# GpSimd's gathers and roots in another order, with the plan's places moved to suit, in a two-layer gated cross-attention kernel

## The chip, the cores and the metric

One core of a Trainium2 chip. The metric is device time in microseconds of one execution, median of the runs; lower is better.

## The reference, cut to what matters

x has 32 batches of 128 tokens of width 128. Four parts follow each other, each added to x with a gate:

```
x = x + tanh(g_xattn[0]) * cross_attention_16_heads(layernorm(x), ctx)      # L0
x = x + tanh(g_ffn[0])   * experts(layernorm(x))                            # L0, 8 experts, top 2, 128 -> 512 -> 128
x = x + tanh(g_xattn[1]) * softmax((n Wq + bq)(ctx Wk + bk)^T / sqrt(128)) (ctx Wv + bv)   # L1, n = layernorm(x)
x = x + tanh(g_ffn[1])   * mlp(layernorm(x))                                # L1, fake-quantised weights with LoRA, 128 -> 512 -> 128, gelu
```

layernorm takes mean and variance of each token's row and divides by the root of variance plus 1e-5. The experts' weights of a token are a softmax over its two best router logits. All is float32.

## The kernel before

**Stages.** x stays in SBUF as x_sb, 128 partitions (tokens) x 32 batches x 128. Up to about 534 us the first attention runs and the tokens are routed: each token's row is scattered to a place in a DRAM table (slot_rows) by its expert. Then comes `rest()`, which this change touches. It works on 23 tiles of 512 slots each for the experts, then for each of 8 groups of 4 batches: gather the two expert outputs of each token and add them to x, second attention, MLP.

**Places.** The order is written out by a planner, class `Plan` (L105 to L162). The work is cut into jobs (`JOBS`): tiles 0 to 22 at positions 0 to 22, the MLPs of the groups at `MLP_AT`, the others are empty (None). Each position has four places (s = 4p + c, c = 0 to 3, 160 in all), and TensorE, ScalarE and VectorE each loop over all places in the same order. At place s TensorE does `down(s)`, `up(s + 3)`, turns the next job's rows at c = 2 (`turn`, into the one buffer turn_ps), turns back a tile's result at c = 1, and then the steps of the plan for that place. An engine takes its work strictly in this order and waits with semaphores. A tile's place has three matmuls up (high and low parts, L1427 to L1429) and three down (L1449 to L1451), an MLP's one up (L1434) and four narrow ones down (L1460).

**Steps of a group g**, each with its place in a table of the plan: `gather` (GpSimd, L1808), `stat` (VectorE adds the second output to x, L1786, and takes statistics, L1714 and L1717), `norm` (VectorE, L1722, needs GpSimd's root a_root), `turn` (TensorE L1415, ScalarE copies to q1), `scores` (TensorE L1546, VectorE maximum L1790, ScalarE exponential L1629), `prob` (TensorE transposes the exponentials L1552, ScalarE copies), `out` (TensorE L1558, VectorE adds to x, L1778, and takes the MLP's statistics), `mlp_norm` (VectorE L1722, needs GpSimd's m_root). `add_mlp` (L1671) adds the MLP's result one position behind the job, and SyncE stores the group. With the plan of before the places are, for g = 0, 1, 2, 3, 7: stat 72, 81, 90, 99, 135; norm 74, 83, 92, 101, 137; turn 77, 87, 95, 104, 139; out 86, 95, 103, 112, 144; mlp_norm 88, 96, 104, 116, 149. On VectorE, within one place, norm comes first, then mlp_norm, the split of a tile's hidden values, results, out, stat and scores.

**GpSimd** (L1802 to L1847) has no positions of its own, only an order worked out from them. Group g is gathered by eight indirect DMAs: four of the first output with an add into x_sb (L1818, semaphore y_first[g]) and four of the second into y_second (L1821, two buffers). Ahead of a group's first gather it waits for the tiles with that group's outputs to be stored (`tiles_before`: 15 for groups 0 to 3, then 17, 19, 21, 23) and for the statistics of group g-2, which free the y_second buffer. `root(g, ...)` (L1823 to L1826) waits for a group's statistics (a_var or m_var), adds epsilon and takes the power -1/2. In order, before: gather 0, attention root 0, gather 1, attention root 1, gather 2 (with its four firsts ahead of its four seconds), MLP root 0, attention root 2, gather 3, MLP root 1, and so on.

**Small work between.** `fold(i)` (L1493 to L1516): 16 products that make the second attention's keys (i < 8, L1507) and values (L1511) from ctx_one, each read out of the shared bank att_ps by ScalarE one place later (t_key_out, t_val_out). fold(0) waits for ctx_one (ctx_back). `lora(0)`, `lora(1)` (L1481 to L1491, same bank) make the LoRA parts of the MLP's weights, which VectorE uses in `prepare(t)` (lora_used). Places are in `FOLDS`, `LORA` and `FIRST_PREPARED`.

**SyncE** (L1849 to L1905) issues loads of w and xs for tile n + 4 when tile n is done, stores of its result, and `fill()`, eight copies that blank the tail of each expert's rows, ahead of load 7 of x. Before the loop over jobs it issues the first eight loads, then ctx_one (1.44 MB) and its row of ones, the MLP's weights (quant), and nine small loads.

Of the kernel before, what the change touches and what calls it, by code (L numbers as in the profile page):

```python
# [12 lines left out]
P = 128  # L13
BATCH, TOK, DIM = 32, 128, 128
# [6 lines left out]
GB = 4  # L21
# [68 lines left out]
def flat(ap):  # L90

    return ap.rearrange("p a b -> p (a b)")
# [6 lines left out]
def tiles_before(g):  # L99

    return EARLY + max(EXPERTS, 2 * (g + 1))

class Plan:  # L105

    MLP_AT = (24, 26, 28, 31, 33, 35, 36, 39)
    JOBS = [("tile", j) for j in range(TILES)] + [None] * (MLP_AT[-1] + 1 - TILES)
# [4 lines left out]
    GATHER_EVERY, GATHERED = 9, 8  # L114
    FIRST_PREPARED, LORA = 11, {(13, 1): 0, (17, 0): 1}
    RANK, POS, TOTAL, OPENED, START, LIES, ROWS, TABLE = 0, 1, 5, 6, 9, 10, 13, 14
    FOLDS = {s: i for i, s in enumerate([*range(15, 52, 3), 59, 62, 65])}

    def __init__(self):
        self.gather, self.stat, self.norm, self.turn, self.scores, self.prob, self.out, self.mlp_norm = ({} for _ in range(8))  # L120
        for g in range(GROUPS):
# [52 lines left out]
def network(nc, d, x, out, keep):  # L174
# [1144 lines left out]
    def rest():  # L1319

        with ExitStack() as ctx:
# [70 lines left out]
            with nc.Block() as block:  # L1392
                @block.tensor
                def _(pe):
# [99 lines left out]
                    def fold(i):  # L1494
# [26 lines left out]
                    for s in range(PLAN.POSITIONS):  # L1521
# [20 lines left out]
                        for g in PLAN.groups(PLAN.scores, s):  # L1542
                            pe.wait_ge(lora_used, 2)
# [256 lines left out]
                def _(pool):  # L1800
# [7 lines left out]

                    def gather(g, n, b):

                        if n == 0 and b == 0:
                            for i in range(2):
                                pool.wait_ge(y_stored[i], 16 * ((tiles_before(g) + 1 - i) // 2))
                            if g > 1:
                                pool.wait_ge(a_var, g - 1)
# [22 lines left out]
                    for s in range(PLAN.POSITIONS):  # L1838
                        for g in PLAN.groups(PLAN.out, s):
                            root(g, m_mv, m_veps, m_rstd, m_var, m_root)  # L1840
                        for g in PLAN.groups(PLAN.stat, s):
                            root(g, a_mv, a_veps, a_rstd, a_var, a_root)
                        for g in range(GROUPS):
                            if PLAN.gather[g] <= s < PLAN.gather[g] + GB:
                                for i in range(2):
                                    k = 2 * (s - PLAN.gather[g]) + i
                                    gather(g, k // GB, k % GB)  # L1847

                @block.sync  # L1849
                def _(sp):  # L1850
# [25 lines left out]
                    for j in range(BUFS):  # L1876
                        load_x(j)
                        load_w(j)
                    sp.dma_start(ctx_one[0:CDIM, :, :], d["ctxT"].rearrange("c (b t) -> c b t", b=BATCH)).then_inc(ctx_back, 16)
                    sp.dma_start(flat(ctx_one[CDIM:CDIM + 1, :, :]), ones[0:BATCH * CTX // P, :]).then_inc(ctx_back, 16)  # L1880
                    sp.dma_start(quant[:, 0, :], d["w_fcT"]).then_inc(quant_in, 16)
                    sp.dma_start(quant[:, 1, :].rearrange("p (c d) -> p c d", c=FCH),
                                 d["w_pjT"].rearrange("(c p) d -> p c d", p=P)).then_inc(quant_in, 16)
                    for out_, in_ in smalls:
                        sp.dma_start(out_, in_).then_inc(small_in, 16)
                    for job in PLAN.JOBS:
                        kind, n = job or (None, None)
                        if kind == "tile":
# [11 lines left out]
                            if n + BUFS == EARLY - 1:  # L1900
                                fill()
                        if kind == "mlp":
                            sp.wait_ge(x_done, n + 1)
                            sp.dma_start(out.rearrange("b t d -> t b d")[:, batches(n), :], x[:, batches(n), :]).then_inc(stored, 16)
# [46 lines left out]
```

## Time and profile before

| | us |
|---|---|
| runs, median of 3 | 882.81 (878.34 to 887.95) |
| the profiled execution's own time | 884.07 |
| its span | 882.1 |
| TensorE busy in it | 778.1 |
| VectorE, ScalarE, GpSimd busy | 629.4, 526.9, 405.4 |
| mean granted clock of TensorE | 0.95 |

The profile is of one execution. Its span goes from the first to the last instruction; the execution took 2.0 us more. All times below are us from the start of the span. `rest()` begins at 534; its tiles are done at about 741.

### The profile page before, as it was taken

Reading aid. Unit: us, or ns where it says so; the run is one execution under the profiler, and the core shown is the slowest. Engines: PE = TensorE matmul, PEld = TensorE weight load, DVE = VectorE, ACT = ScalarE, POOL = GpSimd, SP = SyncE. Lnnn points to the kernel's source line nnn. Section 1 sums busy time; section 2 is a strip of 40 time slices with the busy share of each in tenths; the row PEclk is TensorE's granted clock in tenths of the full one; section 3 lists DMA queues with packets and bytes.
Section 4 is the critical chain, followed back from the end, with each engine's and each line's share of the span. In section 5 each row is a group of like instructions: output and inputs, shape, how many; then the busy total and the mean of one; then the engine's idle time right before and its main releaser. Section 6 shows DMA issues by size and latency. Waiting matters only on the chain. (4 is left out here: it accounts for less than half of the span.)

```text
span 882.1 us, 14037 instructions
## 1 busy us (share of the span) xinstructions
PE 778.1 (88%) x4417; PEld 644.5 (73%) x4417; DVE 629.4 (71%) x1902; ACT 526.9 (60%) x952; POOL 405.4 (46%) x638
## 2 busy tenths in 40 slices
PE   4979999999999999999999984988999977766786
PEld 4769888888888789788888873766888755554554
DVE  3778989889889888898888873864677875433432
ACT  0746676666666667666666653765777675354341
POOL 0025446657566557565666471400001556666510
PEclk8979999999999999999999996998999998996789
DMA  7623014224233233243331106976666732222101
GB/s 177 182 58 113 28 52 128 82 62 142 77 108 104 72 123 93 55 140 86 104 101 42 51 24 250 254 217 217 215 200 211 219 104 64 43 42 43 32 17 36
DMA packets 47456, 96.26 MB, mean 109 GB/s; under 512 B 13828, under 2 KB 29767, under 8 KB 42471
## 3 DMA queue, kind: packets, MB, share of 16 engines
q1 hardware_dynamic: 39511, 86.88, 33.0%
q0 software_dynamic: 7680, 8.43, 4.3%
q8 instruction: 36, 0.59, 0.3%
q14 instruction: 37, 0.30, 0.1%
q10 hardware_dynamic: 192, 0.06, 0.0%
HBM read 73.51 MB, written 46.52 MB: 136 GB/s over the span
## 5 line engine op out<-in xcount | busy, mean ns | idle before, releaser
L1184 POOL TENSOR_TENSOR prob<-expd,inv 128x464 f32<-128x464 f32 (+1 forms) x256 | 144.8, 585 | 171.3 <-DVE inv L1077 160.1
L913 PEld LDWEIGHTS acc<-vals,probT 120*128 120x128 f32 x1024 | 134.4, 192 | 7.4 <-issue 0.9
L913 PE MATMUL acc<-vals,probT 120*128 120x128 f32 x1024 | 135.4, 275 | 0.7 <-issue 0.7
L985 ACT ACTIVATE vals<-val_ps 116x512 f32<-116x512 f32 x128 | 76.4, 597 | 83.9 <-PE val_ps L861 83.8
L1067 DVE TENSOR_TENSOR keys_lo<-key_ps,keys_hi 128x464 fp32r<-128x464 f32 x123 | 78.1, 635 | 39.2 <-ACT keys_hi L1008 34.1
L1014 ACT ACTIVATE expd<-shifted 128x480 f32<-128x480 f32 x128 | 77.0, 602 | 34.5 <-DVE shifted L1087 34.5
L1087 DVE TENSOR_TENSOR shifted<-score_ps,top 128x464 f32<-128x464 f32 (+1 forms) x256 | 92.5, 403 | 4.3
L868 PE MATMUL probT_ps<-ident,prob 128*120 128x128 f32 x512 | 79.9, 278 | 17.4 <-POOL prob L1184 15.9
L1083 DVE TENSOR_REDUCE top<-score_ps 128x4 f32<-128x464 f32 (+1 forms) x256 | 87.7, 384 | 6.8 <-PE score_ps L861 6.5
L980 ACT ACTIVATE probT<-probT_ps 120x512 f32<-120x512 f32 x128 | 76.3, 596 | 26.9 <-PE probT_ps L868 26.5
L1074 DVE TENSOR_REDUCE total<-expd 128x4 f32<-128x464 f32 (+1 forms) x256 | 89.8, 392 | 3.3 <-ACT expd L1014 2.0
L1584 ACT ACTIVATE hid<-hid_ps,w 128x512 f32<-128x512 f32 x92 | 63.2, 688 | 46.3 <-PE hid_ps L1429 42.4
L1654 DVE TENSOR_TENSOR hid_lo<-hid,hid_hi 128x512 fp32r<-128x512 f32 x92 | 63.4, 694 | 36.8 <-ACT hid_hi L1586 34.9
L868 PEld LDWEIGHTS probT_ps<-ident,prob 128*120 128x120 f32 x512 | 56.7, 139 | 26.0 <-POOL prob L1184 25.1
L1818 POOL DMA_INDIRECT x_sb<-slot_outputs,slot_of_token x32 | 51.4, 1606 | 52.3 <-DMA slot_outputs<-yo 43.7
L1008 ACT ACTIVATE keys_hi<-key_ps 128x464 fp32r<-128x464 f32 x123 | 68.3, 555 | 9.3 <-PE key_ps L861 6.9
L838 POOL DMA_INDIRECT slot_rows<-route_x,pos_u x64 | 66.1, 1033 | 11.8 <-issue 11.8
L859 PE MATMUL score_ps<-keys_hi,xnT_hi 128*128 128x480 f32 x128 | 59.6, 466 | 0.4 <-DVE keys_lo L1067 0.4
L859 PE MATMUL key_ps<-ctx_hi,a_hi 96*128 96x464 f32 x123 | 49.6, 404 | 3.1 <-PEq L271 2.6
L859 PE MATMUL val_ps<-b_hi,ctxg_hi 96*120 96x512 f32 x128 | 51.0, 398 | 0.0
L861 PE MATMUL val_ps<-b_hi,ctxg_lo 96*120 96x512 f32 x128 | 50.8, 397 | 0.0
L1449 PE MATMUL y_ps<-hid_hi,w 128*128 128x512 f32 x92 | 44.7, 486 | 6.5 <-DVE hid_lo L1654 6.5
(325 smaller groups left out, 1768.5 us busy)
## 6 DMA issues: line engine op xcount, KB each, us to landing
w<-expert_rows SPq DMA_DIRECT2D x23, 1026.5 KB, 5.3
slot_outputs<-in_x SPq DMA_DIRECT2D x96, 211.0 KB
expert_rows<-expert_split SPq DMA_DIRECT2D x16, 512.0 KB, 3.7
xs<-slot_rows SPq DMA_DIRECT2D x23, 258.0 KB, 3.4
slot_outputs<-yo SPq DMA_DIRECT2D x23, 256.0 KB, 2.0
slot_rows<-in_x SPq DMA_DIRECT2D x15, 258.0 KB, 3.3
vals<-vipa_scratch SPq DMA_DIRECT2D x128, 8.0 KB
expert_in<-in_w1T SPq DMA_DIRECT2D x8, 256.0 KB, 2.8
```

The source lines that it names most:

```text
L859: nc.tensor.matmul(out, a[0], b[0], start=True, stop=False)
L868: mm = nc.tensor.transpose(probT_ps[0:CTX, h * TOK:(h + 1) * TOK], prob[s % 2][:, h, :], ident[:, :])
L913: mm = nc.tensor.matmul(acc[:, b * DIM:(b + 1) * DIM], probT[:, h * TOK:(h + 1) * TOK], vals[s % 2][:, h * DIM:(h + 1) * DIM], start=(s == ...
L980: nc.scalar.activation(probT[:, :], probT_ps[0:CTX, :], ACT.Copy).then_inc(probT_ready, 1)
L985: nc.scalar.activation(vals[u % 2][0:ORG, :], val_ps[0:ORG, :], ACT.Copy).then_inc(vals_ready, 1)
L1008: nc.scalar.activation(keys_hi[q % 2][:, :, h, 0:ORG], key_bank(s)[:, 0:GB * ORG].rearrange("p (b k) -> p b k", b=GB), ACT.Copy).then_inc( ...
L1014: nc.scalar.activation(expd[u % 2][:, :, :], shifted[u % 2][:, :, :], ACT.Exp).then_inc(exp_ready, 1)
L1067: nc.vector.tensor_tensor(keys_lo[q % 2][:, :, h, 0:ORG], (key_ps if s == 0 and g else key_bank(s - 1))[:, 0:GB * ORG].rearrange("p (b k) ...
L1074: op = nc.vector.tensor_reduce(total[:, u % 2, seg, :], part, AX.X, ALU.add)
L1083: op = nc.vector.tensor_reduce(top[:, u % 2, seg, :], part, AX.X, ALU.max)
L1087: op = nc.vector.tensor_tensor(out, part, bcast(top[:, u % 2, seg, :], n), ALU.subtract)
L1184: op = nc.gpsimd.tensor_tensor(out, part, bcast(inv[:, u % 2, seg, :], n), ALU.mult)
```

## The change

It rewrites GpSimd's loop and moves places in the plan. GpSimd: the four gathers of the second output of group g+1 are issued ahead of the attention root of g, the four of the first output behind it, with the MLP root of g-1 between the second and the third of them. Plan: stat one place later (`GATHERED` 9), norm three places behind stat (was 2), the turn one place behind norm + 1 for groups 0 to 4 (was 2); MLP jobs at 25, 27, 29, 31, 34, 35, 37, 39; folds from place 22 in place of 15, the last at 77; LoRA and the preparation of weights one position later. The places are now, for g = 0, 1, 2, 3, 7: stat 73, 82, 91, 100, 136; norm 76, 85, 94, 103, 139; turn 79, 87, 96, 105, 140; out 87, 95, 104, 114, 146; mlp_norm 92, 100, 108, 116, 149. The number of positions stays 40. The waits of TensorE on t_val_out and lora_used follow the new order in the bank. SyncE: ctx_one is loaded behind load 7 of x, quant and the small loads behind load 8.

```diff
 class Plan:
-    MLP_AT = (24, 26, 28, 31, 33, 35, 36, 39)
-    JOBS = [("tile", j) for j in range(TILES)] + [None] * (MLP_AT[-1] + 1 - TILES)
+    MLP_AT, TILE_AT = (25, 27, 29, 31, 34, 35, 37, 39), (*range(23), )
+    JOBS = [None] * (MLP_AT[-1] + 1)
+    for j, p in enumerate(TILE_AT):
+        JOBS[p] = ("tile", j)
...
-    GATHER_EVERY, GATHERED = 9, 8
-    FIRST_PREPARED, LORA = 11, {(13, 1): 0, (17, 0): 1}
+    GATHER_EVERY, GATHERED = 9, 9
+    FIRST_PREPARED, LORA = 12, {(14, 1): 0, (18, 0): 1}
...
-    FOLDS = {s: i for i, s in enumerate([*range(15, 52, 3), 59, 62, 65])}
+    FOLDS = {s: i for i, s in enumerate([*range(22, 56, 3), 62, 65, 68, 77])}
...
-            self.norm[g] = self.stat[g] + 2
+            self.norm[g] = self.stat[g] + 3
             wide = int(g < 5)
-            self.turn[g] = self.clear_of(2, self.norm[g] + 1 + 2 * wide)
+            self.turn[g] = self.clear_of(2, self.norm[g] + 1 + 1 * wide)
...
 TensorE: lora(0)
-                            pe.wait_ge(t_val_out, 5)
+                            pe.wait_ge(t_val_out, 4)
 TensorE: lora(1)
-                            pe.wait_ge(t_val_out, GROUPS)
+                            pe.wait_ge(t_val_out, GROUPS - 1)
 TensorE: fold(i)
-                        if i == GROUPS + 5:
+                        if i == GROUPS + 4:
                             pe.wait_ge(lora_used, 1)
+                        if i == GROUPS + 7:
+                            pe.wait_ge(lora_used, 2)
 TensorE: scores of group g
-                            pe.wait_ge(lora_used, 2)
+                            pe.wait_ge(t_val_out, GROUPS)
...
 GpSimd
+                    def stored_and_free(g):
+                        for i in range(2):
+                            pool.wait_ge(y_stored[i], 16 * ((tiles_before(g) + 1 - i) // 2))
+                        if g > 1:
+                            pool.wait_ge(a_var, g - 1)
+
                     def gather(g, n, b):
-                        if n == 0 and b == 0:
...
...
-                    for s in range(PLAN.POSITIONS):
-                        for g in PLAN.groups(PLAN.out, s):
-                            root(g, m_mv, m_veps, m_rstd, m_var, m_root)
-                        for g in PLAN.groups(PLAN.stat, s):
-                            root(g, a_mv, a_veps, a_rstd, a_var, a_root)
-                        for g in range(GROUPS):
-                            if PLAN.gather[g] <= s < PLAN.gather[g] + GB:
-                                for i in range(2):
-                                    k = 2 * (s - PLAN.gather[g]) + i
-                                    gather(g, k // GB, k % GB)
+                    def gather_second(g):
+                        stored_and_free(g)
+                        for b in range(GB):
+                            gather(g, 1, b)
...
+                    gather_second(0)
+                    for b in range(GB):
+                        gather(0, 0, b)
+                    for g in range(GROUPS):
+                        ahead = g + 1 < GROUPS
+                        if ahead:
+                            gather_second(g + 1)
+                        attention_root(g)
+                        for b in range(GB):
+                            if b == GB // 2 and g:
+                                mlp_root(g - 1)
+                            if ahead:
+                                gather(g + 1, 0, b)
+                    mlp_root(GROUPS - 1)
...
 SyncE: from behind the first four load_x and load_w into the loop over PLAN.JOBS
+                            if n + BUFS == EARLY:
+                                sp.dma_start(ctx_one[0:CDIM, :, :], ...).then_inc(ctx_back, 16)
+                                sp.dma_start(flat(ctx_one[CDIM:CDIM + 1, :, :]), ...).then_inc(ctx_back, 16)
+                            if n + BUFS == EARLY + 1:
+                                sp.dma_start(quant[:, 0, :], d["w_fcT"]).then_inc(quant_in, 16)
+                                sp.dma_start(quant[:, 1, :]..., ...).then_inc(quant_in, 16)
+                                for out_, in_ in smalls:
+                                    sp.dma_start(out_, in_).then_inc(small_in, 16)
```

## Rows read from the trace of the kernel before

**Rows 1.** The chain that ended last, by line, from the page.
```profile
POOL x_sb L1818 4%; POOL y_second L1821 2%; PE y_ps L1449 2%; PE hid_ps L1434 2%; PE y_ps L1450 2%; PE hid_ps L1429 2%; PE y_ps L1451 2%; PE hid_ps L1428 2%; PE hid_ps L1427 2%; PE turn_ps L1415 2%; PE y_ps L1460 1%; DVE xn L1722 1%; POOL a_rstd L1826 1%; DVE a_stats L1714 1%; PE att_ps L1511 1%
```

**Rows 2.** Busy time in windows: us from the start, window, each engine, TensorE's clock, DMA share, GB/s.
```profile
679.00:720.00 41.00, 36.55 (x191) 29.14 (x190) 30.58 (x61) 29.78 (x53) 22.94 (x18) 1.00 0.66 187
742.00:762.00 20.00, 14.46 (x75) 10.96 (x76) 8.65 (x38) 9.58 (x21) 12.94 (x13) 0.84 0.24 50
```

**Rows 3.** Waits from 679 us on: in total, times, longest.
```profile
PE turn_ps L1415 <- DVE xn L1722: 36.4, 9, 6.4
POOL a_veps L1825 <- DVE a_mv L1717: 31.8, 8, 7.6
...
DVE xn L1722 <- POOL m_rstd L1826: 22.6, 6, 6.1
```

**Rows 4.** Timeline of VectorE, turns 1 to 3: start, us, what, idle before.
```profile
721.27 0.38 DVE L1717 BATCH_NORM_AGGREGATE a_mv<-a_stats 128x2 f32<-128x6 f32 x4
...
742.31 0.38 DVE L1717 BATCH_NORM_AGGREGATE a_mv<-a_stats 128x2 f32<-128x6 f32 x4
...
758.04 1.11 DVE L1722 TENSOR_SCALAR xn<-x_sb,m_mv,m_rstd 128x128 f32<-128x128 f32 x4 [6.06 <-POOL m_rstd L1826]
...
759.63 0.68 DVE L1786 TENSOR_TENSOR x_sb<-x_sb,y_second 128x512 f32<-128x512 f32 x1
...
761.26 0.38 DVE L1717 BATCH_NORM_AGGREGATE a_mv<-a_stats 128x2 f32<-128x6 f32 x4
```

**Rows 5.** Timeline of VectorE, the end.
```profile
842.73 0.38 DVE L1717 BATCH_NORM_AGGREGATE a_mv<-a_stats 128x2 f32<-128x6 f32 x4
...
862.25 1.12 DVE L1778 SCALAR_TENSOR_TENSOR x_sb<-out_ps,inv,x_sb 128x128 f32<-128x128 f32 x4 [6.41 <-PE out_ps L1558]
...
864.31 0.38 DVE L1717 BATCH_NORM_AGGREGATE m_mv<-m_stats 128x2 f32<-128x6 f32 x4
```

**Rows 6.** Timeline of GpSimd, one turn.
```profile
742.78 0.23 POOL L1825 TENSOR_SCALAR a_veps<-a_mv 128x4 f32<-128x4 f32 x1 [4.92 <-DVE a_mv L1717]
...
744.30 1.67 POOL L1818 DMA_INDIRECT x_sb<-slot_outputs,slot_of_token  x1 [0.18 <-issue]
...
751.83 0.99 POOL L1821 DMA_INDIRECT y_second<-slot_outputs,slot_of_token  x1 [0.30 <-issue]
...
756.61 0.26 POOL L1825 TENSOR_SCALAR m_veps<-m_mv 128x4 f32<-128x4 f32 x1
...
761.73 0.23 POOL L1825 TENSOR_SCALAR a_veps<-a_mv 128x4 f32<-128x4 f32 x1 [3.73 <-DVE a_mv L1717]
```

**Rows 7.** DMA issues: size, median us to landing.
```profile
ctx_one<-in_ctxT SPq DMA_DIRECT2D x1, 1440.0 KB, 14.8
...
x_sb<-slot_outputs,slot_of_token POOLq DMA_INDIRECT x32, 3.4
```

**Rows 8.** Timeline of TensorE at tile 7's turn and at place 87.
```profile
599.04 1.08 PE L1415 MATMUL turn_ps<-ident,xs 128*128 128x128 f32 x4 [5.87 <-DMA xs<-slot_rows]
...
728.86 0.48 PE L1449 MATMUL y_ps<-hid_hi,w 128*128 128x512 f32 x1
```

**Rows 9.** The chain in order of time: a value fold and the second LoRA product.
```profile
670.29 0.88 PE att_ps L1511 x8
...
687.17 1.08 PE att_ps L1490 x8
```

**Rows 10.** Timeline of SyncE: start, us of issue, what.
```profile
548.60 3.81 SPq L1885 DMA_DIRECT2D b_row<-in_b_proj  x4
...
593.43 0.35 SPq L1862 DMA_DIRECT2D xs<-slot_rows  x1
...
604.73 0.34 SPq L1858 DMA_DIRECT2D w<-expert_rows  x1
```

**Rows 11.** Busy time in one more window, as rows 2.
```profile
595.00:600.00 5.00, 0.95 (x5) 0.99 (x6) 0.09 (x1) 0.00 (x0) 0.00 (x0) 0.58 1.00 336
```

**Rows 12.** All gathers into x: duration ns min/median/max.
```profile
L1818 POOL DMA_INDIRECT x_sb<-slot_outputs,slot_of_token x32: 1535/1558/1850, 679.7 to 831.7; - x32
```

More of the change, by code:

```diff
@@ L1807, in own @@
                         pool.wait_ge(p_own2, taken.next(p_own2))
-                    def gather(g, n, b):
-                        if n == 0 and b == 0:
-                            for i in range(2):
-                                pool.wait_ge(y_stored[i], 16 * ((tiles_before(g) + 1 - i) // 2))
-                            if g > 1:
-                                pool.wait_ge(a_var, g - 1)
+                    def stored_and_free(g):
[3 more added lines that the diff above has]
+                            pool.wait_ge(a_var, g - 1)
+                    def gather(g, n, b):
                         rows = bass.IndirectOffsetOnAxis(ap=slot_of[:, g, n * GB + b:n * GB + b + 1], axis=0)
@@ L1836, in _, with attention_root, mlp_root @@
                     nc.gpsimd.partition_all_reduce(most_all[:, :], most[:, :], P, bass.bass_isa.ReduceOp.max).then_inc(all_ok, 1)
-                    for s in range(PLAN.POSITIONS):
-                        for g in PLAN.groups(PLAN.out, s):
-                            root(g, m_mv, m_veps, m_rstd, m_var, m_root)
-                        for g in PLAN.groups(PLAN.stat, s):
-                            root(g, a_mv, a_veps, a_rstd, a_var, a_root)
-                        for g in range(GROUPS):
-                            if PLAN.gather[g] <= s < PLAN.gather[g] + GB:
-                                for i in range(2):
-                                    k = 2 * (s - PLAN.gather[g]) + i
-                                    gather(g, k // GB, k % GB)
+                    def gather_second(g):
+                        stored_and_free(g)
+                        for b in range(GB):
+                            gather(g, 1, b)
+                    def attention_root(g):
+                        root(g, a_mv, a_veps, a_rstd, a_var, a_root)
+                    def mlp_root(g):
+                        root(g, m_mv, m_veps, m_rstd, m_var, m_root)
+                    gather_second(0)
[12 more added lines that the diff above has]
+                    mlp_root(GROUPS - 1)
                 @block.sync
@@ L1878, in _ @@
                         load_w(j)
[L1879 to L1885, printed above, removed]
                     for job in PLAN.JOBS:
@@ L1901, in _ @@
                                 fill()
+                            if n + BUFS == EARLY:
+                                sp.dma_start(ctx_one[0:CDIM, :, :], d["ctxT"].rearrange("c (b t) -> c b t", b=BATCH)).then_inc(ctx_back, 16)
+                                sp.dma_start(flat(ctx_one[CDIM:CDIM + 1, :, :]), ones[0:BATCH * CTX // P, :]).then_inc(ctx_back, 16)
+                            if n + BUFS == EARLY + 1:
+                                sp.dma_start(quant[:, 0, :], d["w_fcT"]).then_inc(quant_in, 16)
+                                sp.dma_start(quant[:, 1, :].rearrange("p (c d) -> p c d", c=FCH),
+                                             d["w_pjT"].rearrange("(c p) d -> p c d", p=P)).then_inc(quant_in, 16)
+                                for out_, in_ in smalls:
+                                    sp.dma_start(out_, in_).then_inc(small_in, 16)
                         if kind == "mlp":
```

## The prediction

> **What bounds the kernel now.** I read the chain that ended last, then windows of busy time, then the waits of the last 200 us, then GpSimd's and VectorE's timelines there, last the stretch around 599 us. In the chain the costliest single line is GpSimd's gather of the first expert output into x, which is no arithmetic [rows 1]. The windows say where: from 679 to 720 us TensorE is busy 36.6 of 41 us, bound by the tiles; from 742 to 762 it is busy 14.5 of 20 [rows 2]. From 679 on TensorE waits 36.4 us for normalised rows, VectorE 22.6 us for the MLP root and GpSimd 31.8 us for the attention statistics [rows 3]: a loop in which each waits for the next.
>
> I call t(g) the end of group g's attention statistics on VectorE: t(1) = 721.7, t(2) = 742.7, t(3) = 761.6 [rows 4], t(7) = 843.1 [rows 5]: 121.4 us for six turns, 20.2 each. In GpSimd's timeline a turn is: attention root at 742.78, first gather at 744.30 (1.52 us), eight gathers to 756.61 (12.31 us), the MLP root of the group before, and nothing until the next statistics at 761.73 [rows 6]. That MLP root reaches VectorE at 758.04 after 6.06 us of idling, and only then come the next statistics [rows 4]. The loop is roots, gathers and VectorE's work in a row, though the gathers need neither.
>
> **GpSimd's order.** Nothing is added or taken: 64 gathers and 16 roots stay. New is that the four second-output gathers of g+1 stand ahead of the attention root of g, and the MLP root of g-1 after two of the four first-output gathers. A turn of GpSimd's own work is 12.31 for the gathers and 1.52 for each root [rows 6], 15.4 us. Behind the last first-output gather come its landing, 3.4 us from issue [rows 7], and the add with statistics, 2.0 us (759.63 to 761.6) [rows 4], 5.4 us; beside them stand that gather's own 1.9 us (744.30 to 751.83 is four) and four second-output gathers, 4.8 us (751.83 to 756.61) [rows 6], 6.7 us. So data and statistics hide behind gathers and GpSimd is the bound, if VectorE comes to its place in time. The two waits that the gathers keep (stored tiles, and statistics of g-2 for the second-output buffer) lie a turn back by then.
>
> **The MLP root in the middle** is a new wait: GpSimd stops there until the MLP statistics of g-1 are ready, with two gathers behind it and behind these the statistics of g+1. I walked the plan's new places in order (statistics, norm, turn, output, MLP norm: 91, 94, 96, 104, 108 for group 2; 100, 103, 105, 114, 116 for group 3). From t(g): root 1.5, normalisation 1.3, then output and MLP statistics of g-1, 2.4 (862.25 to 864.7 in the row [rows 5]): ready at t+5.2. GpSimd comes there at t + 1.5 + 3.8 = t+5.3. They meet; up to 0.8 us is lost, and I take 16.0 a turn (ends: 15.4, nothing lost, and 20.2, as now). The turn from 6 to 7 is longer, since group 6's output stands ahead of group 7's statistics on VectorE, and its scores' maximum behind MLP 5's normalisation: root 1.5, two gathers 3.8, root 1.5, normalisation 1.1, an estimated 6 for maximum, exponentials, transpose and output product, 2.4 and 2.0 for the two statistics, 18 us (ends 15.4 and 21.6, the attention chain of group 7 by itself, 843.1 to 864.7 [rows 5]).
>
> **The first turn** is still paced by tiles. Group 0's output and MLP statistics stand at place 87, five behind group 1's statistics (82), and tiles go on until 91. TensorE came to place 87 at 728.86 [rows 8]. To it I add 4.2 us of the next part, and fold 15 and the second LoRA product, which now lie between 72 and 87, 0.88 + 1.08 [rows 9]; I take off 2 us in which VectorE waited for roots that have a place more now. So 733, MLP statistics at 738, the root until 739.5, two gathers with landing until 745, t(2) = 747 (742.7 before). The MLP jobs at 25 to 37 in place of 24 to 36 cost nothing: TensorE has gaps there [rows 2], and the last job stays at 39; without gaps they would cost up to the four places of a job.
>
> **The loads moved on SyncE.** Before, ctx_one, quant and nine small loads come right behind the first eight loads; now they wait behind load 7 of x, issued at 593.43 [rows 10]. Fold 0 (place 22, before 15) stands on TensorE behind tile 7's turn, which waits for x until 599.04 [rows 8]. ctx_one took 14.8 us to land in a full queue [rows 7]. At the 336 GB/s of 595 to 600 [rows 11] its 1.44 MB take 4 to 5 us behind load 7 of w: landing at 603.5 (ends 600 and 593.9 + 14.8 = 608.7), a stall of 3.5 us (0 to 8.6) with all of TensorE's queue behind it. Folds 0 to 2 lay in time ahead of 599 that TensorE idles anyway, 5.87 us [rows 8]; two folds more and one LoRA product less now lie in busy time until place 72, 2 x 0.88 - 1.08 = 0.7 us [rows 9]. Together 4.2 us. The eleven issues behind load 8 take SyncE at most 0.95 us each [rows 10], until about 609; load 9 of w, at 604.73 before [rows 10], would wait for its tile until 608 anyway, and three tiles are buffered: 0 (1 to 3 without that cover). The shifted waits on t_val_out and lora_used keep some two places' distance: 0, at most 1 us each.
>
> **The sum.** t(2) 747, four turns of 16.0 give t(6) = 811, 18 more t(7) = 829. Behind it stood 39.0 us, 21.6 of attention and 17.4 from the MLP statistics to the end [rows 5]. The 21.6 held MLP 5 and 6 ahead of the scores; MLP 5 now starts earlier against it and MLP 6 stands behind the output, so I count 2.8 for root and norm, 1.2 behind the rest of MLP 5, and 11.5 for the attention: 15.5. Tail 33 (ends 31 and 39). Span 862 against 882.1. The profiled execution took 884.07, 2.0 beside its span: 864; the median of the runs, 882.81, lies 1.3 below it: 863.
>
> **A rule against it.** The first-output gathers took 1535 to 1850 ns, median 1558 [rows 12], while VectorE had work in most of their time: what VectorE costs a gather is at most 0.3 us, and the sum has 0 for it. The Trainium skill (SBUF — State Buffer, section "SBUF: two separate sides") says that GpSimd can't write a DMA's descriptors while VectorE holds the port pair that they share, and this change lays more gathers beside VectorE's statistics and normalisations.
>
> **Rivals.**
> (a) TensorE becomes the bound. For: 14.46 us busy in a turn of 20 [rows 2] leave 1.5 in one of 16, and it takes its work in order. Against: the clock there is 0.84, and fewer gaps make it warmer. A turn of 17.8 gives 5 x 1.8 = 9 more, 872.
> (b) Gathers slowed by VectorE: at the row's maximum 8 x 0.3 = 2.4 us a turn, 12 in five, 875. Against: the spread is this small in the tile stage too, where VectorE is busiest. This is the mechanism of the skill's page.
> (c) ctx_one lands at its late end, and that goes through: 5 us, 868.
> (d) Given back: later statistics, norms and MLP jobs hold VectorE until a turn is 20 again: 747 + 100 + 33 + 2 - 1.3 = 881.
> (e) Slower. The MLP root between the gathers closes a longer loop: where the output isn't ready when GpSimd comes to it, the statistics wait for two gathers, these for the root, the root for the output, and this for scores of the same turn. That chain alone took 21.6 [rows 5]; with root and gathers, part overlapped, 24 a turn give 747 + 120 + 33 + 1 = 901. It decides from turns of 20.4 on, (882 - 33 - 747)/5. Against: the output of g-1 stands ahead of turn g on TensorE, so it is there before.
>
> **Chances.** Forecast 0.55 (own range 855 to 870), (a) 0.15, (b) 0.05, (c) 0.08, (d) 0.08, (e) 0.09. A measurement of this kernel tells about 1% from no change: 874 and 892. Faster are forecast, (a) and (c), 0.78; the same (b) and (d), 0.13; slower (e), 0.09. The range goes from 849 (no stall, turns of 15.4) to 878, beyond (b).
>
> **What would show it.** Right: TensorE waits for ctx_one from 600 to some 604; t(2) at 745 to 749, later than before; t(2) to t(6) 16 apart, with GpSimd nearly without idle time there; t(7) near 829 and 33 us before the end. Wrong: over 2 us of idling ahead of the MLP roots in later turns (e); VectorE waiting for landings; TensorE busy through without waits for xn (a); ctx_one landing past 606 (c). The forecast itself falls if a turn is over 18.5 us.

## The result, and the profile after

| | before | after |
|---|---|---|
| runs, median | 883.50 us (878.34 to 887.95, 4 runs) | 872.84 us (868.40 to 878.22, 4 runs) |
| ratio, 95% interval | 1 | 0.9891 (0.9851 to 0.9931) |
| span of the profiled execution | 882.1 | 876.2 |

The change saves 1.1%, 10.7 us. The forecast was 863, 19.8 us less than before. The profiled execution of after took 878.22 us, 5.4 above its median; it is the slowest of the four, so spans are compared below from one fixed point, and medians beside them.

The two loads first. TensorE's timeline after, at tile 7's turn and at fold 0:

```profile
603.38 1.09 PE L1417 MATMUL turn_ps<-ident,xs 128*128 128x128 f32 x4 [12.68 <-DMA xs<-slot_rows]
609.96 1.94 PE L1511 MATMUL att_ps<-ctx_one,fold 96*128 96x480 f32 x2 [5.49 <-DMA ctx_one<-ones]
```

Before, the turn came at 599.04 [rows 8], the folds had run ahead of it, and nothing waited behind. SyncE's timeline after (start, us of issue), and the DMA issues of 590 to 612 (KB each, median us to landing):

```profile
595.31 0.34 SPq L1883 DMA_DIRECT2D xs<-slot_rows  x1
595.70 0.54 SPq L1917 DMA_DIRECT2D ctx_one<-in_ctxT  x1
596.28 1.01 SPq L1918 DMA_DIRECT2D ctx_one<-ones  x1
...
603.42 2.43 SPq L1924 DMA_DIRECT2D bT_fc<-in_b_fcT  x1
...
616.43 0.38 SPq L1879 DMA_DIRECT2D w<-expert_rows  x1
```

```profile
ctx_one<-in_ctxT SPq DMA_DIRECT2D x1, 1440.0 KB, 9.3
...
ctx_one<-ones SPq DMA_DIRECT2D x1, 15.0 KB, 13.5
```

The view's 9.3 us are not when ctx_one's 1.44 MB are all there. Both loads count on one semaphore, ctx_back, up to 32, and 9.3 is the sixteenth of these 32 arrivals, whichever load it came from. In the trace's DMA records the packets of 15,360 bytes, which only ctx_one's load has in this stretch, end at 608.5, 12.8 us after its issue. The thirty-second arrival is at 609.8, 13.5 us after the issue of the row of ones, and fold 0 waits for all 32. Load 7 of x, whose issue stands 0.4 us ahead of ctx_one's, takes 603.38 - 595.31 = 8.1 us to be used, before 599.04 - 593.43 = 5.6 [rows 8, 10]. And load 9 of w is issued 11.7 us later than before [rows 10].

Then GpSimd's timeline at its first root and in the turn from group 3's to group 4's statistics:

```profile
708.57 0.95 POOL L1827 DMA_INDIRECT y_second<-slot_outputs,slot_of_token  x1 [0.30 <-issue]
718.30 0.25 POOL L1831 TENSOR_SCALAR a_veps<-a_mv 128x4 f32<-128x4 f32 x1 [8.78 <-issue]
...
761.59 0.26 POOL L1831 TENSOR_SCALAR a_veps<-a_mv 128x4 f32<-128x4 f32 x1
761.93 1.04 POOL L1832 TENSOR_TENSOR a_rstd<-a_veps,neg_half 128x4 f32<-128x4 f32 x1
...
766.81 0.23 POOL L1831 TENSOR_SCALAR m_veps<-m_mv 128x4 f32<-128x4 f32 x1
...
775.99 0.95 POOL L1827 DMA_INDIRECT y_second<-slot_outputs,slot_of_token  x1 [0.30 <-issue]
776.95 0.28 POOL L1831 TENSOR_SCALAR a_veps<-a_mv 128x4 f32<-128x4 f32 x1
```

From 761.59 to 776.95 GpSimd has no wait longer than the 0.3 us between two issues: 15.36 us a turn, as forecast, where it waited 3.73 to 4.92 us for statistics before [rows 6]. But at 718.30 it begins a root whose input has long been there. VectorE's timeline after shows this, and the turns:

```profile
712.91 0.38 DVE L1721 BATCH_NORM_AGGREGATE a_mv<-a_stats 128x2 f32<-128x6 f32 x4
...
719.80 1.37 DVE L1726 TENSOR_SCALAR xn<-x_sb,a_mv,a_rstd 128x128 f32<-128x128 f32 x4 [3.22 <-POOL a_rstd L1832]
...
773.62 0.69 DVE L1790 TENSOR_TENSOR x_sb<-x_sb,y_second 128x512 f32<-128x512 f32 x1 [2.74 <-DMA x_sb<-slot_outputs,slot_of_token]
...
775.26 0.38 DVE L1721 BATCH_NORM_AGGREGATE a_mv<-a_stats 128x2 f32<-128x6 f32 x4
...
790.56 0.38 DVE L1721 BATCH_NORM_AGGREGATE a_mv<-a_stats 128x2 f32<-128x6 f32 x4
...
806.54 0.38 DVE L1721 BATCH_NORM_AGGREGATE a_mv<-a_stats 128x2 f32<-128x6 f32 x4
...
824.04 0.38 DVE L1721 BATCH_NORM_AGGREGATE a_mv<-a_stats 128x2 f32<-128x6 f32 x4
...
841.90 1.12 DVE L1782 SCALAR_TENSOR_TENSOR x_sb<-out_ps,inv,x_sb 128x128 f32<-128x128 f32 x4 [5.64 <-PE out_ps L1562]
...
845.86 0.38 DVE L1721 BATCH_NORM_AGGREGATE a_mv<-a_stats 128x2 f32<-128x6 f32 x4
```

The ends of the statistics are t(0) = 713.3 and, read in the same way, t(1) = 741.3, t(2) = 760.3, t(3) to t(7) = 775.6, 790.9, 806.9, 824.4, 846.2; the end is at 876.2. The waits from 679 us on (in total, times, longest), to be held against [rows 3]:

```profile
DVE x_sb L1790 <- DMA x_sb<-slot_outputs,slot_of_token: 18.9, 5, 5.5
POOL a_veps L1831 <- DVE a_mv L1721: 18.8, 2, 10.3
PE turn_ps L1417 <- DVE xn L1726: 17.4, 7, 5.5
POOL m_veps L1831 <- DVE m_mv L1721: 16.3, 4, 11.5
```

TensorE's waits for normalised rows fall from 36.4 to 17.4 us. VectorE now waits for landings, yet no time hangs on it: at t(3) the statistics are 1.3 us ahead of the root, which stands directly behind the last gather. Windows after (columns as rows 2) for the stretch without folds, one turn, and the last 30 us:

```profile
590.00:612.00 22.00, 3.84 (x11) 2.10 (x10) 3.06 (x5) 1.54 (x4) 0.00 (x0) 0.58 0.92 263
...
776.00:791.00 15.00, 14.70 (x91) 10.84 (x90) 7.70 (x32) 10.27 (x20) 12.90 (x12) 1.00 0.28 54
...
846.00:876.00 30.00, 26.49 (x156) 18.86 (x154) 9.47 (x34) 13.15 (x25) 3.79 (x6) 1.00 0.12 36
```

In a turn of 15 us TensorE is busy 14.7: it stands close to being the bound, at full clock.

### The profile page after: what moved, and what is told of

It reads as the page before. It is cut to its first block and busy times, and to the rows that moved or that the text cites. A ratio compares the mean times of both kernels' runs of the same rounds, so it can differ in the third digit from the quotient of the medians.

```text
span 876.2 us, 14036 instructions
## 1 busy us (share of the span) xinstructions
PE 778.6 (89%) x4417; PEld 645.4 (74%) x4417; DVE 629.5 (72%) x1902; ACT 525.2 (60%) x950; POOL 407.0 (46%) x638
## 5 line engine op out<-in xcount | busy, mean ns | idle before, releaser
L1069 DVE TENSOR_TENSOR keys_lo<-key_ps,keys_hi 128x464 fp32r<-128x464 f32 x123 | 78.1, 635 | 38.1 <-ACT keys_hi L1010 32.9
L870 PE MATMUL probT_ps<-ident,prob 128*120 128x128 f32 x512 | 80.4, 279 | 17.5 <-POOL prob L1186 16.1
L1588 ACT ACTIVATE hid<-hid_ps,w 128x512 f32<-128x512 f32 x92 | 63.4, 689 | 46.8 <-PE hid_ps L1431 43.0
L1824 POOL DMA_INDIRECT x_sb<-slot_outputs,slot_of_token x32 | 55.0, 1719 | 8.3 <-issue 8.3
L1827 POOL DMA_INDIRECT y_second<-slot_outputs,slot_of_token x32 | 31.0, 970 | 45.8 <-DMA slot_outputs<-yo 36.3
```

The lines of the kernel that those rows point to most:

```text
L870: mm = nc.tensor.transpose(probT_ps[0:CTX, h * TOK:(h + 1) * TOK], prob[s % 2][:, h, :], ident[:, :])
L1069: nc.vector.tensor_tensor(keys_lo[q % 2][:, :, h, 0:ORG], (key_ps if s == 0 and g else key_bank(s - 1))[:, 0:GB * ORG].rearrange("p (b k) ...
L1824: nc.gpsimd.indirect_dma_start(x[:, g * GB + b, :], None, ys_dram[:, :], rows, compute_op=ALU.add)\
```

## The experiments

Ratios are to the kernel before on the same chip, with 95% intervals; the medians of before were 883.42 (first four), 883.67 (next four) and 883.12 us (last four). The table has the working numbers of each profiled execution: how long turn 0 to 1, the turn 1 to 2, the three turns 2 to 5, the turns 5 to 6 and 6 to 7 and the stretch behind t(7) took. The last column, t(0) to the end, is their sum; it is free of whatever happened ahead of t(0).

| kernel | t(0) | 0-1 | 1-2 | 2-5 | 5-6 | 6-7 | tail | t(0) to end |
|---|---|---|---|---|---|---|---|---|
| before | 699.5 | 22.2 | 21.0 | 58.0 | 23.8 | 18.7 | 39.0 | 182.6 |
| after | 713.3 | 28.0 | 19.0 | 46.7 | 17.5 | 21.8 | 30.0 | 162.9 |
| e1 | 705.1 | 25.5 | 19.0 | 46.8 | 17.7 | 21.4 | 29.9 | 160.4 |
| e2 | 704.4 | 26.2 | 18.3 | 46.7 | 17.1 | 22.6 | 30.0 | 160.8 |
| e3 | 700.3 | 30.8 | 20.2 | 48.8 | 21.7 | 19.4 | 38.9 | 179.8 |
| e4 | 708.2 | 22.5 | 21.2 | 57.9 | 23.6 | 18.8 | 39.0 | 183.1 |
| e5 | 708.9 | 22.4 | 18.9 | 46.5 | 18.4 | 22.4 | 29.9 | 158.5 |
| e6 | 700.3 | 22.1 | 20.1 | 48.5 | 21.5 | 19.3 | 38.8 | 170.2 |
| e7 | 701.7 | 21.7 | 18.7 | 55.8 | 17.5 | 22.8 | 30.0 | 166.4 |
| e8 | 696.2 | 21.7 | 18.3 | 46.5 | 17.0 | 22.8 | 29.9 | 156.1 |
| e9 | 699.3 | 22.2 | 21.0 | 57.9 | 23.2 | 19.2 | 35.7 | 179.3 |
| e10 | 698.5 | 22.2 | 19.5 | 55.8 | 23.2 | 19.2 | 39.1 | 179.1 |
| e11 | 703.8 | 25.4 | 18.9 | 46.6 | 17.9 | 21.5 | 30.0 | 160.2 |
| e12 | 703.3 | 21.7 | 18.3 | 46.5 | 18.3 | 15.3 | 38.1 | 158.1 |

The first four take the change apart along its three parts: the loads and folds, GpSimd's order, the places of groups and MLP jobs.

**e1, loads early.** After, with SyncE's loads back where they were.

```diff
                     for j in range(BUFS):
                         load_x(j)
                         load_w(j)
+                    sp.dma_start(ctx_one[0:CDIM, :, :], ...)
+                    ...   # ones, quant and the small loads, as before
                     for job in PLAN.JOBS:
```

> The changed kernel with one part undone: ctx_one, quant and the small loads are issued right behind the first eight loads again; folds, plan and GpSimd's order stay as changed. Theory L (the moved loads ate the missing gain: they make x of tile 7 land 3 us later and fold 0 start 8.4 us later): TensorE waits until about 600 as before, everything behind is 8 to 9 us earlier, about 864 us, ratio to before 0.978. Rival P (the gain is lost in the tile stage, by GpSimd's idling ahead of the first attention root and the new order itself): no more than 2 us better than the changed kernel, ratio 0.987 to 0.989.

866.19 us, 0.9797 (0.9773 to 0.9822). Against after's 0.9891 that is 0.9 of a per cent, some 7 to 8 us: 6.7 between the medians, 8.3 by the ratios. In TensorE's timeline fold 0 follows the turn with no wait:

```profile
600.46 1.08 PE L1417 MATMUL turn_ps<-ident,xs 128*128 128x128 f32 x4 [10.45 <-DMA xs<-slot_rows]
601.34 1.80 PE L1511 MATMUL att_ps<-ctx_one,fold 96*128 96x480 f32 x2
```

**e2, loads and folds early.** e1, with the folds, LoRA, preparation and their waits at their old places too.

```diff
-    FIRST_PREPARED, LORA = 12, {(14, 1): 0, (18, 0): 1}
-    FOLDS = {s: i for i, s in enumerate([*range(22, 56, 3), 62, 65, 68, 77])}
+    FIRST_PREPARED, LORA = 11, {(13, 1): 0, (17, 0): 1}
+    FOLDS = {s: i for i, s in enumerate([*range(15, 52, 3), 59, 62, 65])}
```

> As e1, and the folds, the LoRA products, the preparation and their waits at the places of before as well, so that folds 0 to 2 lie in time in which TensorE waits for tile 7; plan of the groups and GpSimd's order as changed. Theory L: 1 to 2 us better than e1, about 862 us, ratio 0.976. If the folds' places don't matter: as e1.

865.30 us, 0.9781 (0.9748 to 0.9814): the 0.9 us to e1 can't be told from nothing, so the folds' move is worth little with the loads early. The estimate of 0.7 us isn't contradicted.

**e3, order only.** Before, with GpSimd's new order and nothing else.

```diff
-                    for s in range(PLAN.POSITIONS):
-                        ...
+                    gather_second(0)
+                    ...   # GpSimd's block as in the change
```

> The kernel before with GpSimd's new order alone; all places, folds and loads as before. If the order carries the gain: turns of 15.4 to 17 us between the statistics of groups 2 and 6, 862 to 866 us, ratio 0.98. If the order needs the later places (VectorE would wait at norm, at stat and at the MLP norm one place too early): turns of 18 us and more, 872 us and more, ratio 0.988 or above.

882.24 us, 0.9999 (0.9973 to 1.0025). The forecast gave this part all that the turns behind t(2) were to gain, 18.4 us (81.7 to 64 and 18.7 to 18), and by itself it gains nothing. The table says why: the turns 2 to 5 fall from 58.0 to 48.8 us, but the turn from 0 to 1 grows from 22.2 to 30.8, and the tail stays at 38.9.

**e4, loads and folds late only.** Before, with the parts that e2 takes out of the change: the loads late, and the folds, LoRA, preparation and their waits at the new places. The diff is e1's and e2's, reversed.

> The kernel before with the loads on SyncE moved late and the folds, LoRA products, preparation and their waits at the new places; GpSimd's order and the groups' places as before. Theory L: fold 0 starts at about 608 in place of tile 7's work at 600, 8 to 10 us are lost and nothing behind hides them: 892 us, ratio 1.010. If the tile stage or GpSimd's loop hides them: 884, ratio 1.00.

891.19 us, 1.0081 (1.0051 to 1.0111): 7.8 us lost, all of it ahead of t(0), 708.2 against 699.5. The loss has the size of e1's gain: the price is about the same with and without the rest of the change.

**The first root.** In both e3 and after, the first attention root starts 5.0 to 6.5 us behind its statistics, though GpSimd's last gather is over long before, and the trace puts the idle time down to "issue". GpSimd's program has something there that has no row in the timeline. After, and before (line, instruction):

```
L1842 ISA
L1842 ISA most_all<-most 128x2
L1827 DMA y_second<-slot_outputs,slot_of_token 128x128 x4
L1824 DMA x_sb<-slot_outputs,slot_of_token 128x128 x4
L1827 DMA y_second<-slot_outputs,slot_of_token 128x128 x4
L1831 ISA
L1831 TENSOR_SCALAR a_veps<-a_mv 128x4

L1818 DMA x_sb<-slot_outputs,slot_of_token 128x128 x4
L1821 DMA y_second<-slot_outputs,slot_of_token 128x128 x4
L1825 ISA
L1825 TENSOR_SCALAR a_veps<-a_mv 128x4
```

```profile
699.68 0.47 POOL L1825 TENSOR_SCALAR a_veps<-a_mv 128x4 f32<-128x4 f32 x1 [6.90 <-DVE a_mv L1717]
```

So the reload was there before, in idle time that the trace puts down to the statistics, which ended at 699.47; four more gathers ahead of it use up that idle time. Its length isn't one number: the root of before stands 0.2 us behind its statistics and those of e4, e9 and e10, with the old order too, 0.4 to 0.5, where 0.1 is usual; there it took some 6.8 to 7.1 us, and 8.05 to 8.7 in e3, e1, e2, e11 and after. What makes the difference is open. e5 and e6 put a small operation with no user right behind partition_all_reduce, where GpSimd then waits 36 to 44 us for the first stored tiles anyway; so the reload comes to stand there.

**e5, reload early.** After, with one line more.

```diff
                     nc.gpsimd.partition_all_reduce(most_all[:, :], most[:, :], P, ...)
+                    own(nc.gpsimd.tensor_scalar(m_veps[:, :], neg_half[:, :], EPS, None, ALU.add))
```

> The changed kernel with one small GpSimd operation (four numbers per partition, its result overwritten later) right behind the reduction over partitions, where GpSimd idles until tile 14 is stored. GpSimd's stream holds an unnamed ISA instruction ahead of the first ordinary operation behind that reduction; in the changed kernel it stands behind the seconds of group 1, and the first attention root starts 5.0 us after its statistics, 8.8 us after the last gather. Theory R (that instruction takes about 8 us and is now on the path): the root starts within 0.3 us of its statistics, group 0's normalisation and the tiles behind it come 3 to 5 us earlier, 868 to 870 us, ratio to before 0.984. If the 5 us are the gathers' own (a full descriptor ring, slow landing), they stay: ratio 0.989.

870.16 us, 0.9865 (0.9835 to 0.9895). The interval overlaps with after's, so the ratio alone doesn't show it; the trace does. GpSimd's timeline in e5 at the new operation, which now has the idle time ahead of it, and at the first root, whose statistics end at 708.87:

```profile
659.26 0.69 POOL L1843 TENSOR_SCALAR m_veps<-neg_half 128x4 f32<-128x4 f32 x1 [8.82 <-issue]
...
708.95 0.31 POOL L1831 TENSOR_SCALAR a_veps<-a_mv 128x4 f32<-128x4 f32 x1 [3.85 <-DVE a_mv L1721]
```

The first root in e3, where they end at 700.29:

```profile
706.80 0.25 POOL L1827 TENSOR_SCALAR a_veps<-a_mv 128x4 f32<-128x4 f32 x1 [8.13 <-issue]
```

The turn 0 to 1 falls from 28.0 to 22.4 us. This also rules out the rival in the expectation: the gathers are as many as in after, and the root doesn't wait for them.

**e6, order and reload.** e3 with the same line.

> The kernel before with GpSimd's new order and the small operation of e5; no place, fold or load moved. In the order alone (e3) the first root came 6.5 us late, t(1) lay at 731 against 721.7, and the time was that of before. Theory R: the first root on time, t(1) 5 to 7 us earlier, 875 to 877 us, ratio 0.992. If the first turn is long for the MLP root between the gathers alone, no more than 1 us better than e3: 882, ratio 0.999.

875.15 us, 0.9912 (0.9880 to 0.9944), its interval wholly below e3's. GpSimd's order gains 0.9% once the reload is out of its way, and loses all of that to it otherwise: 30.8 against 22.1 us from t(0) to t(1).

**e7, places only.** e2 with GpSimd's order of before, which is before with these lines alone:

```diff
-    MLP_AT = (24, 26, 28, 31, 33, 35, 36, 39)
-    GATHER_EVERY, GATHERED = 9, 8
-            self.norm[g] = self.stat[g] + 2
-            self.turn[g] = self.clear_of(2, self.norm[g] + 1 + 2 * wide)
+    MLP_AT = (25, 27, 29, 31, 34, 35, 37, 39)
+    GATHER_EVERY, GATHERED = 9, 9
+            self.norm[g] = self.stat[g] + 3
+            self.turn[g] = self.clear_of(2, self.norm[g] + 1 + 1 * wide)
```

> The kernel before with the groups' later places alone (statistics, normalisation, turn, MLP jobs); loads, folds, LoRA and GpSimd's order as before. If order and places only work together: turns stay 19 to 20 us, and the time is 882 to 888, ratio 1.00 or above. If the places carry the gain by a shorter tail (30 against 39 us in e2): 875, ratio 0.991.

869.67 us, 0.9834 (0.9798 to 0.9871): the largest gain of any part, 14 us. The prediction had the MLP jobs' later places at nothing in the turns, and 6 us for their order in the tail. It lies in the turn 5 to 6 (23.8 to 17.5), the tail (39.0 to 30.0) and some 4.5 us in turns 1 to 5; the turn 6 to 7 gives 4.1 back. The windows of the tail, before and e7:

```profile
843.00:882.00 39.00, 30.94 (x154) 21.25 (x154) 9.05 (x32) 13.17 (x24) 2.58 (x4) 0.87 0.10 28
```

```profile
838.00:868.00 30.00, 26.39 (x155) 18.75 (x154) 9.27 (x32) 13.06 (x24) 2.56 (x5) 1.00 0.12 36
```

TensorE has the same number of instructions left to do behind t(7), 154 and 155. Before, they are busy 30.9 us at a granted clock of 0.87, and 8.1 us are idle; in e7 they take 26.4 us at 1.00 with 3.6 idle. Half of the 9 us are idle time, and half are instructions that take longer at the lower clock. Before, TensorE waits twice there for the normalised rows of an MLP job:

```profile
844.30 0.63 PE L1415 MATMUL turn_ps<-ident,xn 128*128 128x128 f32 x4 [3.03 <-DVE xn L1722]
...
867.43 0.63 PE L1415 MATMUL turn_ps<-ident,xn 128*128 128x128 f32 x4 [2.60 <-DVE xn L1722]
```

Behind the first the granted clock is 0.50 from 846 to 849, the lower of its two levels (1.2 GHz), and behind the second 0.63 from 870 to 873. In e7 no turn waits for rows there, and the clock stays at 1.00 (2.4 GHz).

**e8, early loads and reload.** e2 with the line of e5: both suspected losses taken out at once.

> The changed kernel with loads and folds at the old places (e2) and the small operation of e5. If the late loads and the reload are what the forecast missed and they add up: 2 to 5 us below e2, 861 us, ratio 0.974. If GpSimd's first turn is bound by the tiles anyway: as e2, 865, ratio 0.978.

859.44 us, 0.9739 (0.9703 to 0.9776). It is faster than both kernels, 24 us below before. Its first root is on time: statistics end at 696.18, and

```profile
696.27 0.31 POOL L1829 TENSOR_SCALAR a_veps<-a_mv 128x4 f32<-128x4 f32 x1 [2.60 <-DVE a_mv L1719]
```

e7 to e8 differ by GpSimd's order and that line: 10.2 us. Places (14.0) and order with the line (8.5, e6) add up to 22.5 of the 24.2 us. In the turns 2 to 6 it reads: 81.7 us before, 70.5 with the order alone (e3), 73.3 with the places alone (e7), 63.5 with both (e8).

The last four ask which places gave the gain of e7, which load cost the time, and what is left at the end.

**e9, one MLP job.** Before, with job 6 alone moved.

```diff
-    MLP_AT = (24, 26, 28, 31, 33, 35, 36, 39)
+    MLP_AT = (24, 26, 28, 31, 33, 35, 37, 39)
```

> The kernel before, with one number changed: MLP job 6 sits at 37 in place of 36. Theory A (the shorter tail of the places alone, 30.0 us against 39.0, comes from job 6: at 36 its turn stands on TensorE ahead of the last group's work and stops it for 5.06 + 3.03 us while its normalised rows come, at 37 other work fills that): tail behind the last statistics 30 to 34 us, t(7) unchanged to 1 us, ratio 0.990 to 0.995. Rival B (the tail comes from all the shifted places together, and one job alone only shifts the wait): tail 37 to 39 us, ratio 0.998 to 1.002.

880.59 us, 0.9986 (0.9960 to 1.0012). It lies between the two theories: the tail is 35.7 us, 3.3 of the 9 shorter, and the ratio can't be told from 1, as rival B says. Job 6 alone isn't the cause.

**e10, first MLP jobs.** Before, with jobs 0 to 2 alone moved.

```diff
-    MLP_AT = (24, 26, 28, 31, 33, 35, 36, 39)
+    MLP_AT = (25, 27, 29, 31, 33, 35, 36, 39)
```

> The kernel before, with MLP jobs 0 to 3 at 25, 27, 29, 31 in place of 24, 26, 28, 31 (jobs 0 to 2 a position later). Theory A (what the places give is in the last jobs; the first three cost and give nothing, as forecast): ratio 0.998 to 1.002, turns of 19 to 20 us from t(2) on, tail 39. Rival B (the first jobs' later places free VectorE and TensorE for the attention chain, and that is the turn of 18.4 in place of 19.2 us): t(2) to t(5) 2 to 3 us shorter than the 58 us before, ratio 0.995 to 0.998.

878.13 us, 0.9936 (0.9912 to 0.9960). Theory A, which kept the forecast's "nothing" for these jobs, falls. Rival B has the mechanism and the 2.2 us in the turns 2 to 5, and the gain is a little over its range. Turns 1 to 5 take 75.3 in place of 79.0 us, and of these 2 to 5 the same 55.8 as in e7; tail and turn 5 to 6 stay as before. So 3.7 us of e7's gain are the first three jobs', 3.3 of the tail are job 6's, and the rest, 5.7 us of the tail and some 6 of the turn 5 to 6, comes with job 4 at 34 or with the groups' later statistics, normalisations and turns. Which of these isn't settled: neither was run by itself.

**e11, ctx_one early.** After, with the two loads of ctx_one alone behind the first eight.

```diff
                     for j in range(BUFS):
                         load_x(j)
                         load_w(j)
+                    sp.dma_start(ctx_one[0:CDIM, :, :], ...).then_inc(ctx_back, 16)
+                    sp.dma_start(flat(ctx_one[CDIM:CDIM + 1, :, :]), ...).then_inc(ctx_back, 16)
                     for job in PLAN.JOBS:
...
-                            if n + BUFS == EARLY:
-                                sp.dma_start(ctx_one[0:CDIM, :, :], ...).then_inc(ctx_back, 16)
-                                sp.dma_start(flat(ctx_one[CDIM:CDIM + 1, :, :]), ...).then_inc(ctx_back, 16)
```

> The kernel after, with only the two loads of ctx_one behind the first eight loads, as before; quant and the nine small loads stay late. Of the 7 to 8 us that the late loads cost, theory A puts all on ctx_one, for which fold 0 waited: ratio 0.979 to 0.982, as with all loads early, fold 0 by 602. Rival B: the load of x for tile 7 took 8.1 us to land in place of 5.6 because other late loads shared the queues with it, and the issues of the small loads take SyncE 1.2 to 2.4 us each ahead of the ninth load of w; then quant and the small loads still cost 2 to 4 us of it: ratio 0.983 to 0.987.

867.60 us, 0.9830 (0.9796 to 0.9863). The value is rival B's lower end, but the interval takes in e1's 0.9797 too, and t(0), 703.8, is no later than e1's 705.1. The small loads now issue in 0.42 to 0.89 us each, where they took up to 2.43 after: the slow issues are gone with ctx_one out of the queues ahead of them. Most of the cost is ctx_one's; whether the other late loads cost 1 to 3 us isn't settled.

**e12, last statistics sooner.** e8, with group 7's places one earlier.

```diff
+            if g == GROUPS - 1:
+                self.stat[g] -= 1
             self.norm[g] = self.stat[g] + 3
```

> The kernel with early loads and folds and the early small GpSimd operation, and group 7's statistics, normalisation and turn one place sooner, so that they stand ahead of group 6's output on VectorE, which idled 6.63 us for it there. Theory A (the turn of 22.8 us from 6 to 7 is this order alone; its data are there at 817): turn of 16 to 18 us, t(7) at 816 to 818 in place of 822.4, and as TensorE is busy 26.6 of the last 30 us, most of it comes through: ratio 0.968 to 0.972. Rival B (TensorE's MLP work of jobs 5 to 7 bounds the end, not the last statistics): t(7) 5 us sooner, tail 34 to 35 us, ratio 0.973 to 0.975. Rival C: the last MLP root of group 6 comes later and ends up last: ratio over 0.977.

859.89 us, 0.9745 (0.9714 to 0.9776), the same as e8. The turn 6 to 7 falls from 22.8 to 15.3 us, and the tail grows from 29.9 to 38.1. The ratio is rival B's, though the tail is 3 us longer than B said: group 7's statistics are no bound there, and from t(6) to the end both kernels take some 53 us (52.7 in e8, 53.4 here). TensorE is busy 43.4 and 42.9 of them; that its MLP jobs set this time is a reading, and no run changes them alone.

## Why the prediction went wrong, step by step

**Right: the loop and its bound.** GpSimd's own work bounds the turns with the new order, 46.7 us for three (15.6 each; 16.0 forecast, 15.4 its lower end). The MLP root in the middle costs 2.1 us in the turns 1 to 2 and 5 to 6, 0.6 in the turn 4 to 5 and nothing in the others. Rival (e), the longer loop, didn't occur, nor did (d): the longest turn behind t(2) but the last is 17.5 us. The sign named for (e), over 2 us of idling ahead of an MLP root, was just met in the turn 5 to 6 (2.10), without a turn of the 20.4 us from which (e) decides. Three other steps were wrong.

**Wrong: ctx_one "landing at 603.5".** Fold 0 began at 609.96, with rest() itself 1.4 us later in this execution (GpSimd's first memset of it at 535.71 against 534.31): 608.6, the late end of the term. The stall of 3.5 us was 5.5, and tile 7's x came 2.9 us later besides (603.38 less 1.4 against 599.04), for which the sum had 0. The term of 4.2 us measured 7.8 (e4). The 336 GB/s [rows 11] were the full queues' rate for everything in them, and the sum gave all of it to ctx_one. From 595.7 to 608.5 the queues moved 270 GB/s, and ctx_one got some 115 of them, 1.44 MB in 12.8 us. So its own last packet ended at 607.1 with the 1.4 taken off, and the row of ones came 1.3 us behind it. The late end, worked out from the 14.8 us of before, was right to 0.1 us. That is rival (c), judged at 0.08: it went through, and of the 5 us that it adds to the forecast 3.6 came.

**Wrong: "Nothing is added or taken", of GpSimd's order.** The roots and gathers are the same, but the four gathers moved ahead of the first root take away the idle time that hid the reload. The prediction read GpSimd's idle time of 6.90 us before that root as a wait for statistics, as the trace names it, and didn't ask what else lay in it. It costs 5.0 us at the root and 28.0 - 22.4 = 5.6 over the turn; in medians 2.7 (e5), 5.9 (e2 to e8) and 7.1 (e3 to e6).

**Wrong, the other way: the MLP jobs' later places "cost nothing".** They and the groups' places gain 14 us by themselves, with GpSimd's old order (e7). The prediction asked only what a later place costs where TensorE has gaps, not what an early one had cost: a job whose rows aren't ready stops everything behind it in TensorE's strict order, and before, the granted clock was lower behind two such waits of the tail. Only in the tail did the sum have something for it, 6 us, and there it measured 9. So the forecast credited GpSimd's order with 17.7 us in the turns 2 to 6 of which the places by themselves give 8.4 (81.7 to 73.3), and in the whole the order gave 0 alone (e3) and 8.5 to 10.2 with the reload out of its way (e6, e7 to e8).

**The rest of the sum.** In the profiled execution t(2) came at 760.3 where 747 was forecast: 1.4 from rest()'s start, 5.1 from ctx_one, 5.0 from the reload, and 1.8 that remain, of which one long gather may be the most (last section). The turns 2 to 7 took 86.0, forecast 82; 4 us more, as the turns 5 to 6 (17.5) and 6 to 7 (21.8, forecast 18) hold TensorE's MLP jobs, rival (a) in part: VectorE waits 5.64 us for out_ps ahead of group 7's statistics. But e12 shows that this turn's length doesn't count, since the tail is shorter by as much; forecast 33, measured 30.0. In all 13.3 + 4.0 - 3.0, 14.2 us before rounding: 876.2 against a span of 862. In medians it is 9.8, as the profiled execution lies 5.4 above its median and the forecast had 1.3 for that. Two steps make up the miss: the loads 3.6 (7.8 for 4.2) and the reload 5.9 (e2 to e8) for 0. Without the term for the loads the forecast gains 24.0 us, and e8, with loads and reload out of the way, gains 24.2. That this fits is luck: 8.4 us of what the forecast put down to GpSimd's order are the places', and the order gives about as much less.

**Signs.** "GpSimd with nearly no idle time" in the turns came true from t(2) on but for waits of 0.6 and 2.1 us, and t(2) to t(6) took 64.2 us, forecast 64. The times given for ctx_one, t(2) and t(7) did not come true, and "ctx_one landing past 606" did. "VectorE waiting for landings" came true, and was wrong as a sign against the forecast: those waits end ahead of GpSimd's next root.

## What to carry to other kernels

Before work is moved into an engine's idle time, list that engine's instructions there, those without a row in the timeline too: what the trace calls a wait for data may hide something else that is just as long. Where engines take their work in a strict order, ask of each place both what a later one costs and what the present one makes others wait for; a gain from a new order should be checked against the places that were moved "to suit it". A load moved into full queues gets a part of their rate, and it delays the load in front of it; price it by the time of a like load in such a queue, not by its bytes over the total rate. Where two loads count on one semaphore, a view's time to landing of the first can be too short.

## What the runs showed of the hardware

The twelve gathers that lie between the two in after run ahead of it. A throwaway operation put in an earlier wait takes it out of the path (e5, e6, e8). The Trainium skill (GPSIMD Engine Reference, section "1.1 Terminology") tells of loadable kernel libraries for GpSimd that are brought into its instruction memory by DMA at runtime. The program's name for the instruction, a library reload, and the trace's, MODIFY_POOL_CONFIG, agree with that; what it moves, and by which queue, no run here shows.

The gathers into x, all 32 (duration ns min/median/max), after:

```profile
L1824 POOL DMA_INDIRECT x_sb<-slot_outputs,slot_of_token x32: 1556/1643/3721, 696.4 to 834.4; - x32
```

The median is 0.09 us above that of before [rows 12], and one gather, at 743.40, took 3.72 us while VectorE worked nearly without a pause (3.63 of 3.70 us): twice the longest of before. The same gather is as long in e1, e5 and e11 (3.71 us), and none is over 2.2 us in the other runs. The Trainium skill (SBUF — State Buffer, section "SBUF: two separate sides") has the rule that GpSimd waits while VectorE holds the port pair that they share. The long gather agrees with it but doesn't show it: the next one, at 747.43, took 1.56 us with VectorE as busy. The price here is small, 4 x 0.09 us a turn and 2.1 us once, far from rival (b)'s 2.4 us in every turn.
